# Load end reordered, projection weights made later, and g of six row blocks made singly, in a four-layer graph network

## What was changed

Five things are altered.

- For the first six row blocks g is made one block at a time, not in pairs after the first two; the plan of the bursts counts the blocks that are there accordingly. By the plan, the bursts of blocks 1 to 5 have 2, 3, 1, 4 and 6 steps instead of 2, 4, 4, 6 and 6 (a step is two matmuls), and the units end one block later; the last burst stands behind block 31, where there was none.
- At the end of the load TensorE streams blocks 30 and 31 one after the other, then transposes the maxima, then runs the two last bursts, untransposes chunk 0, and only then spreads the maxima.
- The raw projection weights are loaded after the last but one conversion, to another place in the staging area; VectorE takes their maximum after the small scale tables, and copies the last partial sum out after its work on the maxima's row.
- `w_proj` is no longer made at the end of the load. The raw weights are loaded a second time into `field` (`w_again`) while layer 0 ends; in layer 1's first step ScalarE makes the high halves and VectorE the low halves. TensorE waits for them ahead of the first projection instead of ahead of layer 1.
- The scale tables that need the roots of the degrees are made behind the first `scale`, and a scratch place of the last group of layer 1's operands is moved.

```diff
+ALONE = 6
...
-        there = 2 * (j // 2) + 2
+        there = j + 1 if j < ALONE else 2 * (j // 2) + 2
...
-            first = (b + 1) * T_BYTES if b < NC else 4 * REGION + 2 * T_BYTES
+            first = (b + 1) * T_BYTES if b < NC - 1 else 4 * REGION + 2 * T_BYTES
...
+        w_again = field[:, SPARE:SPARE + 3 * KT * C * 4].bitcast(F32).rearrange("p (l k n) -> p l k n", l=3, k=KT)
...
-        w_raw = part(4 * CW, 3 * KT * C).rearrange("p (l k n) -> p l k n", l=3, k=KT)
+        w_raw = part(5 * CW, 3 * KT * C).rearrange("p (l k n) -> p l k n", l=3, k=KT)
...
-            return j + 1 if j < 2 else j // 2 + 2
+            return j + 1 if j < ALONE else (j + ALONE) // 2 + 1
...
-            sp.wait_ge(a8_made, 2 * T)
+            sp.wait_ge(a8_made, 2 * T - 1)
             for k, w in enumerate((w3, w2t, w1t)):
+                if k == 2:
+                    sp.wait_ge(partial_stored[0], 16 * ((len(stored) + 1) // 2))
                 sp.dma_start(w_raw[:, k], w.rearrange("(k p) n -> p k n", p=P)).then_inc(proj_in, 16)
...
+                    sp.wait_ge(w_proj_made, 1)
...
+                    if i == 2 and s == 0:
+                        has_been_stored(sp, 4, 1)
+                        for k, w in enumerate((w3, w2t, w1t)):
+                            sp.dma_start(w_again[:, k], w.rearrange("(k p) n -> p k n", p=P)).then_inc(proj_in_again, 16)
...
-                used = slice(j, j + 1) if j < 2 else slice(0, 2)
+                used = slice(j % 2, j % 2 + 1) if j < ALONE else slice(0, 2)
...
-                if j > 0 and j % 2 == 0 and j // 2 + 1 < T // 2:
+                if j >= ALONE and j % 2 == 0 and j // 2 + 1 < T // 2:
...
-                if j < 2 or j % 2:
+                if j < ALONE or j % 2:
                     rsqrt_deg(j)
-                if j == 0:
-                    rsqrt_var(1)
+                if j < ALONE and j % 2 == 0:
+                    rsqrt_var(j // 2 + 1)
...
+            def stream(j):
+                pe.wait_ge(diag_added, j + 1)
+                for ch in range(STREAMED):
+                    for c in range(KT):
+                        last = pool_half(acc(ch)[c], ch, c, j, j == 0, j == T - 1)
+                last.then_inc(streamed, 1)
...
-                if i > 0:
+                if 2 * i >= ALONE:
                     pe.wait_ge(g0_made, weighed(2 * i + 1))
                     if i + 1 < T // 2:
                         transpose_h(i + 1)
                 for b in range(2):
                     j = 2 * i + b
-                    if i == 0:
+                    if j == T - 1:
+                        break
+                    if j < ALONE:
                         pe.wait_ge(g0_made, weighed(j))
                         if b == 1:
-                            transpose_h(1)
-                    pe.wait_ge(diag_added, j + 1)
-                    for ch in range(STREAMED):
-                        for c in range(KT):
-                            last = pool_half(acc(ch)[c], ch, c, j, j == 0, j == T - 1)
-                    last.then_inc(streamed, 1)
-                    partial_burst(j, bursts[j])
-                    if b == (i == 0) and i + 1 < T // 2:
+                            transpose_h(i + 1)
+                    stream(j)
+                    if b == 1 and j < ALONE:
                         input_product(i + 1)
                     if j == T - 2:
+                        stream(T - 1)
                         pe.wait_ge(maxes_part_made, 2)
                         nc.tensor.transpose(input_bank[0:4, 0:P], maxes_part[:, :], ident[:, :]).then_inc(maxes_turned, 1)
-            pe.wait_ge(maxes_diag_made, 1)
-            nc.tensor.matmul(maxes_all[:, :], power[0:4, :], maxes_diag[0:4, :], start=True, stop=True).then_inc(maxes_made, 1)
+                    partial_burst(j, bursts[j])
+                    if b == 0 and j >= ALONE and i + 1 < T // 2:
+                        input_product(i + 1)
+            partial_burst(T - 1, bursts[T - 1])
...
+            untranspose(0)
+            pe.wait_ge(maxes_diag_made, 1)
+            nc.tensor.matmul(maxes_all[:, :], power[0:4, :], maxes_diag[0:4, :], start=True, stop=True).then_inc(maxes_made, 1)
+            untransposed_behind = {(3, 20): 1, (3, 30): 2}
...
+                if n == 0:
+                    pe.wait_ge(w_proj_made, 1)
...
-            pe.wait_ge(w_proj_made, 1)
...
+                if g_ == 0:
+                    act.wait_ge(proj_in_again, 16 * 3)
+                    act.wait_ge(w_unit_made, 1)
+                    act.wait_ge(partial_copied, len(UNITS))
+                    for l in range(3):
+                        nc.scalar.activation(w_proj[:, l, 0], w_again[:, l], ACT.Copy, scale=w_unit[:, 1, l:l + 1]) \
+                            .then_inc(w_proj_high, 1)
...
                 lower_pair(i)
-                if i == 0:
-                    weigh(0, 1)
+                alone = 2 * i < ALONE
+                if alone:
+                    weigh(2 * i, 1)
                 if i + 1 < T // 2:
                     norm_pair(i + 1)
-                for u in ended_in[2 * i - 2] if i > 0 else []:
-                    take_partial(u)
-                weigh(2 * i + 1, 1 if i == 0 else 2)
-                for u in ended_in[2 * i - 1] if i > 0 else []:
-                    take_partial(u)
-            for j in (T - 2, T - 1):
-                for u in ended_in[j]:
-                    take_partial(u)
-
+                if alone:
+
+                    for j in (2 * i - 1, 2 * i):
+                        for u in ended_in[j] if j > 0 else []:
+                            take_partial(u)
+                    weigh(2 * i + 1, 1)
+                else:
+                    for u in ended_in[2 * i - 2] if 2 * i > ALONE else []:
+                        take_partial(u)
+                    if 2 * i == ALONE:
+                        for u in ended_in[2 * i - 1]:
+                            take_partial(u)
+                    weigh(2 * i + 1, 2)
+                    if 2 * i > ALONE:
+                        for u in ended_in[2 * i - 1]:
+                            take_partial(u)
...
-            dve.wait_ge(proj_in, 16 * 3)
-            V.tensor_reduce(maxes_part[:, 0:3], w_raw.rearrange("p l k n -> p l (k n)"), AX.X, ALU.max,
-                            apply_absolute_value=True).then_inc(maxes_part_made, 1)
...
+            dve.wait_ge(proj_in, 16 * 3)
+            V.tensor_reduce(maxes_part[:, 0:3], w_raw.rearrange("p l k n -> p l (k n)"), AX.X, ALU.max,
+                            apply_absolute_value=True).then_inc(maxes_part_made, 1)
             dve.wait_ge(maxes_turned, 1)
             after(V.tensor_reduce(maxes_row[0:4, :], input_bank[0:4, 0:P], AX.X, ALU.max))
             V.tensor_scalar(maxes_diag[0:4, :], ident[0:4, 0:4], maxes_row[0:4, 0:1], None, ALU.mult).then_inc(maxes_diag_made, 1)
+            for j in (T - 2, T - 1):
+                for u in ended_in[j]:
+                    take_partial(u)
...
-            after(V.reciprocal(w_unit[:, 1, :], w_unit[:, 0, :]))
-            dve.wait_ge(dinv_made, 1)
-            V.tensor_scalar(out_scale[:, 1, :], dinv[:, :], UNSCALE, None, ALU.mult)
-            after(V.tensor_scalar(g_scale[:, 1, :], dinv[:, :], G_SCALE, None, ALU.mult))
-            for l in range(3):
-                V.tensor_scalar(out_scale[:, 3 - l, :], out_scale[:, 3 - l, :], w_unit[:, 0, l:l + 1],
-                                pooled_unit[:, 0:1], ALU.mult, ALU.mult)
-                last = V.tensor_scalar(w_proj[:, l, 0], w_raw[:, l], w_unit[:, 1, l:l + 1], None, ALU.mult)
-            after(last)
-            for l in range(3):
-                last = V.scalar_tensor_tensor(w_proj[:, l, 1], w_raw[:, l], w_unit[:, 1, l:l + 1],
-                                              w_proj[:, l, 0], ALU.mult, ALU.subtract)
-            last.then_inc(w_proj_made, 1)
-            dve.wait_ge(w_proj_made, 1)
+            V.reciprocal(w_unit[:, 1, :], w_unit[:, 0, :]).then_inc(w_unit_made, 1)
             dve.wait_ge(bias_in, 16 * 4)
+
+            def scales_of_roots():
+
+                dve.wait_ge(dinv_made, 1)
+                V.tensor_scalar(out_scale[:, 1, :], dinv[:, :], UNSCALE, None, ALU.mult)
+                after(V.tensor_scalar(g_scale[:, 1, :], dinv[:, :], G_SCALE, None, ALU.mult))
+
+            def weights_low():
+
+                for l in range(3):
+                    V.tensor_scalar(out_scale[:, 3 - l, :], out_scale[:, 3 - l, :], w_unit[:, 0, l:l + 1],
+                                    pooled_unit[:, 0:1], ALU.mult, ALU.mult)
+                for l in range(3):
+                    dve.wait_ge(w_proj_high, l + 1)
+                    last = V.scalar_tensor_tensor(w_proj[:, l, 1], w_again[:, l], w_unit[:, 1, l:l + 1],
+                                                  w_proj[:, l, 0], ALU.mult, ALU.subtract)
+                last.then_inc(w_proj_made, 1)
+                dve.wait_ge(w_proj_made, 1)
...
+                if b == 0:
```

(11 more changed lines are left out.)

## The program it belongs to

```python
def normed(x): return jnp.maximum(_layernorm(x, axis=-1), 0.0)
deg = jnp.maximum((adj != 0).astype(jnp.float32).sum(-1), 1.0)
# adj: (4096, 4096), zeros and ones, symmetric; x: (4096, 256) float32
# layer 0
A = adj + eye; dinv = rsqrt(A.sum(axis=1)); A = A * dinv[:, None] * dinv[None, :]
h = concatenate([normed(x)[:2048] @ weightr, normed(x)[2048:] @ weightd])
x = x + leaky_relu(A @ h + b0, 0.01)
# layer 1: no self loops added, degree of adj
x = x + (a_norm @ normed(x)) @ W1.T + b1
# layer 2: A = adj + eye, normalized by its own degree
x = x + tanh((A @ normed(x)) @ W2.T + b2)
# layer 3: pooled = a_norm @ h + h, with deg from above
x = x + relu(pooled @ W3 + b3)
```

## The kernel as it stood

| quantity | value |
|---|---|
| time, median of 3 runs | 955.91 us (955.3 to 958.52) |
| time of the profiled execution | 957.34 us, span 955.5 us |
| TensorE busy | 919.7 us (96%) |
| VectorE busy | 507.6 us (53%) |
| ScalarE busy | 312.6 us (33%) |
| GpSimd busy | 140.9 us (15%) |
| granted TensorE clock, mean | 0.993 |
| data moved | 220.71 MB |

### Profiler output for the unedited kernel

The page is one execution under the profiler, slowest core; times in us unless marked ns, Lnnn a source line. Parts: engine busy times, 40 slices in busy tenths (PEclk is TensorE's granted clock), DMA queues, the critical chain, the costliest instruction groups (busy, mean ns, idle before and its releaser), DMA issues.

```text
span 955.5 us, 11832 instructions
## 1 busy us (share of the span) xinstructions
PE 919.7 (96%) x4678; PEld 462.8 (48%) x4678; DVE 507.6 (53%) x1065; ACT 312.6 (33%) x420; POOL 140.9 (15%) x175
## 2 busy tenths in 40 slices
PE   3899999989989999999999999999999999999997
PEld 1455545544444454554545454554545454554544
DVE  4554444446899767585746347273646441222315
ACT  5776677732544213130212214141313310100101
POOL 2112222123232101010111022122100000000000
PEclk9899999999999999999999999999999999999999
DMA  9999999965764775644363276465554385465521
GB/s 370 384 371 375 384 349 404 372 191 214 293 221 166 276 307 189 238 169 176 110 242 111 88 309 219 166 228 203 191 206 154 129 356 198 176 220 180 165 96 45
DMA packets 65655, 220.71 MB, mean 231 GB/s; under 512 B 4416, under 2 KB 43072, under 8 KB 44096
## 3 DMA queue, kind: packets, MB, share of 16 engines
q1 hardware_dynamic: 56480, 182.73, 52.5%
q0 software_dynamic: 5312, 33.56, 8.9%
q10 hardware_dynamic: 3808, 3.67, 1.2%
HBM read 163.32 MB, written 56.62 MB: 230 GB/s over the span
## 4 chain that ended last, share of the span: by engine, by line
PE 68%; DMA 17%; DVE 6%; ACT 5%; issue 2%; SPq 1%; POOL 1%; ACTq 0%; DVEq 0%
PE bank L835 57%; DMA arena<-in_adj 15%; PE bank L785 6%; ACT field L919 4%; PE bank L678 3%; DMA x_between_layers<-arena 1%; DVE arena L1245 1%; DVE stats L1067 1%; PE bank L852 1%; DVE arena L1261 1%; DMA field<-s_slabs 1%; ACT arena L968 1%; DVE field L1293 0%; DMA arena<-in_x 0%; DVE arena L1314 0%
## 5 line engine op out<-in xcount | busy, mean ns | idle before, releaser
L835 PE MATMUL bank<-field 128*128 128x512 fp8e4 x2688 | 586.1, 379 | 1.1 <-DVE field L1297 0.6
L835 PEld LDWEIGHTS bank<-field 128*128 128x128 f16 x2688 | 262.8, 98 | 312.1 <-DVE field L1297 1.1
L678 PE MATMUL bank<-field 128*128 128x512 fp8e4 x1024 | 232.7, 385 | 1.1 <-DVE field L1114 1.1
L678 PEld LDWEIGHTS bank<-field 128*128 128x128 f16 x1024 | 101.5, 99 | 117.9 <-issue 6.8
L919 ACT ACTIVATE field<-arena,tiny 128x2048 fp8e4<-128x2048 f32 x64 | 128.1, 2001 | 51.9 <-DMA arena<-in_adj 51.7
L1344 DVE TENSOR_TENSOR arena<-bank,arena 128x512 f32<-128x512 f32 x48 | 33.0, 690 | 185.7 <-PE bank L835 125.6
L1010 ACT ACTIVATE arena<-arena,pooled_unit 128x512 f16<-128x512 f32 x47 | 32.6, 718 | 175.2 <-DVE arena L1344 113.5
L1002 ACT COPY arena<-bank 128x512 f32<-128x512 f32 x36 | 20.5, 586 | 207.3 <-PE bank L835 207.3
L968 ACT ACTIVATE arena<-arena,ln_bias,ln_scale 128x256 f32<-128x256 f32 x96 | 49.8, 589 | 68.6 <-DVE ln_bias L1273 68.6
L1349 DVE SCALAR_TENSOR_TENSOR arena<-arena,pooled_unit 128x512 f16<-128x512 f32 x47 | 34.2, 750 | 63.1 <-ACT arena L1010 63.1
L785 PE MATMUL bank<-slots,arena 128*128 128x256 f16 x576 | 67.0, 273 | 0.7 <-DVE arena L1451 0.7
(11 more groups left out here) (113 smaller groups left out, 531.0 us busy)
## 6 DMA issues: line engine op xcount, KB each, us to landing
arena<-in_adj SPq DMA_DIRECT2D x64, 1024.0 KB, 7.1
field<-s_slabs SPq DMA_DIRECT2D x60, 1024.0 KB, 5.0
s_slabs<-field POOLq DMA_DIRECT2D x24, 1024.0 KB, 4.9
x_between_layers<-arena SPq DMA_DIRECT2D x24, 512.0 KB, 3.3
arena<-x_between_layers SPq DMA_DIRECT2D x24, 512.0 KB, 5.0
arena<-in_x SPq DMA_DIRECT2D x8, 512.0 KB, 4.5
s_slabs<-field SPq DMA_DIRECT2D x4, 1024.0 KB, 6.4
raw_blocks<-field SPq DMA_DIRECT2D x4, 1024.0 KB, 8.9
```

What stands on the lines that cost most here:

```text
L678: done = nc.tensor.matmul(bank_[:, :], g[:, j, s, c * P:(c + 1) * P], columns(ch, j), start=(first and s == 0), stop=(last and s == 1))
L835: done = nc.tensor.matmul(bank[BANK_OF[k]][:, :], t_at(layer, b)[:, T_PLACE[k], q, h, :], rhs[:, CHUNKS[layer - 1][b] * CT + q, :], start= ...
```

## Measured

About level: a run takes 0.41% more time than it did.

| quantity | before | after |
|---|---|---|
| time, median of 20 runs each | 958.15 us | 961.99 us |
| ratio after to before, 95% interval | | 1.0041 [1.0026, 1.0055] |
| the profiled executions: time, span | 957.34 us, 955.5 us | 961.95 us, 960.0 us |

The kernel became slower by 0.41%, about 3.9 us. Single executions of either kernel spread over some 7 to 10 us, and the traces differ most in how fast the load ran.

The account below looks back on a forecast made before the run. The prediction took transfers to pace the load, TensorE just keeping up, with time winnable only behind it. The next chunk at 218.6 for 220.39 us, 1.8 us sooner, was the whole gain: 954.0 us, range 952.0 to 956.4.

Parts of the forecast that it names:

- Making g singly at the start wins nothing, as the transfers pace the load.: In the load: making g one block at a time was claimed to gain nothing, since transfers set the pace.
- The end of the load: Behind the load: covered waits were to start the next chunk at 218.6 us, 1.8 us sooner, despite one burst more.
- The steps between the last burst and the next chunk: Tail behind the load: maxima's transpose and matmul, VectorE's answer and untransposing chunk 0, estimated at about 2.4 us.
- the shifted burst: Tail behind the load: the plan shifts by one burst, pushing twelve matmuls more there, about 2.6 us.
- Only those 1.8 us go on: After the load: VectorE, free 6 us earlier, still meets the addition at 234.52 us waiting for TensorE's chunk; 1.8 us remain.
- The moved weights: Layer 1's first step: 2.1 us plus small operations on VectorE, claimed hidden, as it is busy 35.18 of 45 us.
- The way named to a slower kernel: Weights delay layer 1's first-step sums and the extra burst outweighs covered waits: about 959 us; chance of slower 0.12.

## Afterwards

### Why the prediction was wrong

**The main cause.** The kernel became 0.41% slower because making g singly for the first six blocks, with the plan of bursts that goes with it, costs more than the new end of the load gains: with g made in pairs again and the old plan the kernel took 953.2 us, 0.9960 of the kernel before, so these two cost 0.81%, 7.8 us. The larger part of it comes from single making (0.46%), and there mostly from the order in VectorE's queue. Before it can make g for the next block (the weighing), VectorE now has to copy out the partial sum of a burst, the extra matmuls with which TensorE fills its time, and so it waits for TensorE. In the trace of the changed kernel VectorE stands 1.99 and 4.00 us at such copies for a burst to end, TensorE then waits 2.95 and 3.93 us for g, and ScalarE, whose copy of TensorE's transposes stands between two conversions, waits 12.3 us in all for them before it can convert the next tile and free its staging buffer. In the chain of work that ended last, VectorE, GpSimd and TensorE stand where the transfers stood, up to 88.7 us. With only those copies moved behind the weighing the kernel took 958.6 us: ScalarE's waits for TensorE were gone, the chain went through the transfers again, and the ratio to the kernel before went from 1.0041 to 1.0010, 3.0 us. The second cause is the plan that goes with it: one burst of twelve matmuls moved behind the load, which took 2.60 us there in the traces and about 3.4 us by the timed ratios (0.9960 to 0.9995, with g in pairs).

**The account, by ratios to the kernel before (958 us).**

| part | ratio | step |
|---|---|---|
| new order at the end of the load and moved weights, g in pairs, old plan | 0.9960 | -0.40%, -3.8 us |
| the same with the shifted plan | 0.9995 | +0.35%, +3.4 us |
| g made singly, copies behind the weighing | 1.0010 | +0.15%, +1.4 us, not clear of zero |
| g made singly, copies ahead of it (the change) | 1.0041 | +0.31%, +3.0 us |

**The step that failed: "Making g singly at the start wins nothing, as the transfers pace the load."** The prediction booked it as zero and did not price the order that it gives to VectorE's queue. It cost 0.46% with its copies (1.0041 - 0.9995), 4.4 us. The transfers pace the load only as long as TensorE keeps up, and it has no spare time there: in the kernel before it is busy 39.84 of 40 us between 60 and 100 us. There a pair of blocks takes it 12.1 us when it waits for nothing (57.95 to 70.06), and the pairs came every 12.3 us on average ((193.43 - 45.84) / 12, from the transposes of the third pair's round to the last).

In the changed kernel's trace the transposes stand 5.9 us behind those of before at 76 us (75.95 to 70.06), and still 5.2 us at the end of the load (between 4 and 6 us on the way). The lag is not worked off in this trace, and it is passed on: through ScalarE's queue it also stops the transfers, 302 GB/s between 76 and 88 us for 380 in the same round before. As the load differs from execution to execution (with g in pairs and the shifted plan it ended 2.9 us late without such waits), the sizes are those of the timed ratios. What the waits cost in clock adds to it: after TensorE's wait of 2.95 us the granted clock was 0.67 from 48 to 53.2 us, and after the one of 3.93 us it was 0.69 from 61 to 70 us, a mean of the 1.2 and 2.4 GHz levels; twenty-four matmuls that take 5.18 us at full clock took 7.42 us there. The kernel before has two such stretches as well, earlier (0.72 from 22 to 28 us behind a wait of 2.32 us, 0.73 from 33.7 to 40 us behind one of 3.77 us), so only a part of this is new.

The Trainium skill says, in "Perfetto Trace Analysis", section Matmuls, that independent groups of matmuls should go through different PSUM banks, so that emptying one overlaps the next group. The trace agrees with it: all partial sums go through one bank, and TensorE's burst at 43.48 us waited 0.74 us for the copy of the unit before.

**The end of the load: right.** Forecast was a next chunk 1.8 us sooner, with one burst more behind the load. Measured from the transposes of the last pair it came 2.3 us sooner (24.69 for 26.96 us), the reduction over the weights ran behind matmuls, and the clock between 212 and 220 us was 1.00 for 0.79. The steps between the last burst and the next chunk, booked at 2.4 us, took 1.96 us (221.39 to 223.35). With g in pairs and the shifted plan, which is nearest to that forecast, the kernel took 957.3 us, 0.9995 [0.9973, 1.0017] of the kernel before, an interval that holds the forecast's 0.998 (1.8 of 956 us). The forecast counted the shifted burst at its length, 2.6 us, and so it measured; with the old plan the same tail is 5.0 us shorter than before.

**"Only those 1.8 us go on": right.** That step said that VectorE's being free 6 us earlier wins nothing, as its chain passes through an addition that waits for TensorE's chunk. That addition comes 14.13 us behind the start of the next chunk in both traces, though VectorE began its first scaling there 0.16 us ahead of that start, for 4.79 us behind it before. From the addition to the last wait ahead of layer 1 the changed kernel's trace is 1.3 us longer (87.04 for 85.73 us), with a clock of 0.79 for 0.92 between 284 and 300 us. This is not shown to come from the change: the three variants of the experiments share this part of it, and from the next chunk to that last wait they took 101.0, 98.9 and 99.5 us, beside 101.2 us in the changed kernel and 99.9 us before.

**The moved weights: right.** The forecast had their 2.1 us on VectorE hidden in layer 1's first step. From the last wait ahead of layer 1's products to the end it takes 635.48 us, 635.25 before; the weights are done before the sum behind them is due.

**The way named to a slower kernel: the wrong one.** The prediction's slower case, 959 us, had the weights delay layer 1's first step, which did not happen. The extra burst, its other half, does cost, but did not outweigh the covered waits: with the shifted plan and g in pairs the kernel took 957.3 us, no slower than before. Single making was in neither half.

### What to carry to other kernels

Where transfers and an engine are both near full, a delay of that engine is a delay of the transfers: look for what stands in order between them (here a copy on ScalarE between two conversions) before booking a change in such a stage as free. When work is cut into smaller steps, read the queue of every engine that hands them on: a copy out of PSUM that waits for TensorE belongs behind the operation that feeds TensorE (here the order of two such copies was worth 3.0 us). And a burst that is moved out of a stage with idle time into one without costs its full length (2.6 us here).

### What was not expected of the hardware

With the load at 404 GB/s between 60 and 100 us, in the trace of the kernel with pairs and the old plan, TensorE was busy 40.00 of 40 us; in the kernel before it was 363 GB/s and 39.84 us, and with pairs and the shifted plan 355 GB/s and 38.79 us. In all three the tiles loaded are the same and ScalarE's waits are nearly all for them (at most 1.1 us for TensorE in the whole load), so the rate differed by over 10% between these three executions, and with it the time that TensorE had to spare, none at 404 GB/s. These are three kernels with one trace each; whether their plans of the bursts have a part in it is not shown.
